# Weight check streamed through the experts, and two layer openings moved into the steps before them

**Profile.** One profiled execution on the slowest core, in us unless ns is written; L12 is line 12 of the kernel. 1 busy time (PEld: TensorE's weight loads), 2 busy tenths in 40 slices (PEclk: granted clock), 3 DMA queues, 4 the chain that ended last, 5 costly groups with the idle time before them and its releaser, 6 DMA issues. The chain is left out here.

```text
span 1353.5 us, 39636 instructions
## 1 busy us (share of the span) xinstructions
PE 1219.1 (90%) x13671; PEld 808.1 (60%) x13671; DVE 1063.2 (79%) x2968; ACT 925.2 (68%) x1280; POOL 537.6 (40%) x743
## 2 busy tenths in 40 slices
PE   2699999999996899985899999999669999999998
PEld 1455555555553677773555555555347878787776
DVE  3799999999965788755899999999357777777763
ACT  0388888888893555541787888787637666767665
POOL 1333333333321232213334333344335565656553
PEclk7699999999998999997899999999869999999999
DMA  3411111111001111102000000000000000000000
GB/s 91 157 38 36 35 35 35 35 35 35 27 10 47 43 35 31 27 18 95 12 15 12 16 12 15 12 12 16 3 1 1 16 15 8 15 8 15 8 15 25
DMA packets 44749, 37.80 MB, mean 28 GB/s; under 512 B 5008, under 2 KB 43472, under 8 KB 44144
## 3 DMA queue, kind: packets, MB, share of 16 engines
q1 hardware_dynamic: 44656, 36.56, 9.8%
HBM read 32.21 MB, written 4.34 MB: 27 GB/s over the span
## 5 line engine op out<-in xcount | busy, mean ns | idle before, releaser
L2111 ACT ACTIVATE a_probs<-psum_all 128x1024 f32<-128x1024 f32 x256 | 248.2, 1022 | 86.5 <-PE psum_all L2026 86.4
L562 ACT ACTIVATE probs<-psum_all,biases 128x1024 f32<-128x1024 f32 x256 | 272.5, 1112 | 37.7 <-PE psum_all L473 36.2
L2457 PE MATMUL psum_all<-ffn_hi,weights_r 128*128 128x512 f32 x704 | 285.9, 406 | 8.7 <-POOL ffn_lo L2417 5.3
L2457 PE MATMUL psum_all<-ffn_lo,weights_r 128*128 128x512 f32 x704 | 279.7, 397 | 0.0
L2417 POOL TENSOR_TENSOR ffn_lo<-ffn_full,ffn_hi 128x512 fp32r<-128x512 f32 x144 | 188.8, 1319 | 126.6 <-ACT ffn_hi L2542 86.8
L2457 PEld LDWEIGHTS psum_all<-ffn_hi,weights_r 128*128 128x128 f32 x704 | 134.2, 191 | 50.2 <-DVE ffn_full L2672 9.5
L2457 PEld LDWEIGHTS psum_all<-ffn_lo,weights_r 128*128 128x128 f32 x704 | 134.7, 191 | 26.6
L2040 PE MATMUL psum_all<-a_probs,vpad 128*32 128x256 f32 x2048 | 137.5, 386 | 2.3 <-DVE a_sums L2264 2.3
L486 PE MATMUL psum_all<-probs,vpad 128*32 128x257 f32 x2048 | 138.0, 387 | 0.7 <-ACT probs L562 0.3
L2554 ACT ACTIVATE ffn_full<-psum_all,scales 128x512 f32<-128x512 f32 x128 | 88.2, 689 | 68.9 <-PE psum_all L2457 68.7
L2417 DVE TENSOR_TENSOR ffn_lo<-ffn_full,ffn_hi 128x512 fp32r<-128x512 f32 x64 | 55.3, 864 | 79.8 <-ACT ffn_hi L2557 79.8
(11 more groups left out here) (226 smaller groups left out, 2628.8 us busy)
## 6 DMA issues: line engine op xcount, KB each, us to landing
a_mod_gate<-modulation_table SPq DMA_DIRECT2D x64, 128.0 KB, 2.9
X<-in_x SPq DMA_DIRECT2D x32, 128.0 KB, 2.9
a_mod_norm<-modulation_table SPq DMA_DIRECT2D x32, 128.0 KB, 3.0
f<-in_f SPq DMA_DIRECT2D x2, 2048.0 KB, 10.1
e_mod_norm<-modulation_table SPq DMA_DIRECT2D x32, 128.0 KB, 2.9
out<-X SPq DMA_DIRECT2D x16, 256.0 KB, 2.3
e_gates<-modulation_table SPq DMA_DIRECT2D x32, 64.0 KB, 2.9
weights<-in_h SPq DMA_DIRECT2D x2, 1024.0 KB, 7.5
```

Of the source, the lines that this page charges most:

```text
L562: nc.scalar.activation(probs[:, c % 4, :, :, 0:T].rearrange("p r k q -> p (r k) q"), SC[c % 2].rearrange("p (a q) -> p a q", q=T), ACT.Tan ...
L2111: nc.scalar.activation(probs[:, c % 4, :, :, :].rearrange("p r k q -> p (r k q)"), SC[c % 2], ACT.Exp, scale=float(np.float32(1.0) / np.sq ...
L2457: ins = nc.tensor.matmul(dst, weights[:, w0:w0 + P], part[layer][:, k, :], start=first and i == 0, stop=last and i == len(parts) - 1)
```

**Starting point.**

| what | value |
|---|---|
| median of 3 runs | 1354.55 us (1353.51 to 1354.78) |
| the profiled execution's own time | 1355.31 us |
| its span | 1353.5 us |
| PE busy | 1219.1 us (90%) |
| DVE busy | 1063.2 us (79%) |
| ACT busy | 925.2 us (68%) |
| POOL busy | 537.6 us (40%) |

**Reference program.**

```python
h = _layernorm(x) * (1 + cb) + sb
x = x + gb * _L0_ffn_ref(h, controller, f1, bias, f2)      # 32 experts, hard choice by group of 32 tokens
...
h = _layernorm(x) * (1 + ca) + sa
q, k, v = split_heads(h @ Wq + bq), split_heads(h @ Wk + bk), split_heads(h @ Wv + bv)
q, k = _rope(q), _rope(k)
probs = softmax(einsum('bhqd,bhkd->bhqk', q, k) / sqrt(D_K))
x = x + ga * (einsum('bhqk,bhkd->bhqd', probs, v) @ Wo + bo)
...
h = _layernorm(x) * (1 + cb) + sb
h = silu(tlin(h, w1, s1)) * tlin(h, w2, s2)                 # 128 -> 512, tlin(x, w, s) = (x @ w.T) * s
h = gelu(tlin(h, h1, s3)); h = gelu(tlin(h, h2, s4))        # 512 -> 512, exact gelu
x = x + gb * tlin(h, w3, s5)                                # 512 -> 128
```

**Modification.** The check of the weights no longer reads the copy in SBUF that the feed-forward uses. Its 5632 columns are loaded a second time in 22 pieces of 256 columns during the experts, one piece a step, and each is rounded by ScalarE, subtracted by GpSimd and summed by ScalarE; the flag is made in the experts' last steps. In the second attention ScalarE only rounds the weights. The first sequence's normalization, transposes, projection, rotation and splitting, and the second sequence's normalization and transposes, move into the experts' last chunk, so the attention's pipeline starts at step -1. The padding of the value tiles moves from a block of its own to GpSimd's first steps of the attention. The feed-forward's scales, the first tile's normalization, transposes, modulation and splitting, and the second tile's normalization and transposes move into the attention's last two or three steps. The two setup blocks between the stages are gone. The moved functions keep their bodies; they are called as following[...], opening[...] and ffn_opening[...] with the engine as an argument.

```diff
@@ experts_0
+            def load_piece(k):
+
+                if 0 <= k < len(pieces):
+                    wait(sp, piece_summed, k - 1)
+                    sp.dma_start(piece[k % 2][:, :], pieces[k]).then_inc(piece_loaded[k % 2], 16)
...
+                if m == NCHUNK - 1:
+                    if s == 4:
+                        following["turn"](pe, 0)
+                    if s == 5:
+                        following["project_qk"](pe, 0, 0)
+                    if s == 6:
+                        following["turn"](pe, 1)
+                if m == NCHUNK - 1 and s == 5:
+                    wait(pe, worst_done, 1)
+                    nc.tensor.matmul(bank[7][0:1, 0:P], worst[:, :], ident[:, :], start=True, stop=True).then_inc(worst_turned, 1)
...
+            def round_piece(k):
+
+                wait(act, piece_loaded[k % 2], 16 * (k // 2 + 1))
+                wait(act, piece_compared, k)
+                nc.scalar.copy(piece_r[:, :], piece[k % 2][:, :]).then_inc(piece_rounded, 1)
+
+            def sum_piece(k):
+
+                wait(act, piece_compared, k + 1)
+                nc.scalar.activation(piece[k % 2][:, :], piece[k % 2][:, :], ACT.Abs,
+                                     accum_out=lost_sums[:, k:k + 1]).then_inc(piece_summed, 1)
...
+                if 0 <= i - 2 < len(pieces):
+                    sum_piece(i - 2)
+                if 0 <= i - 1 < len(pieces):
+                    round_piece(i - 1)
...
+            def compare_piece(k):
+
+                wait(pool, piece_rounded, k + 1)
+                nc.gpsimd.tensor_tensor(piece[k % 2][:, :], piece[k % 2][:, :], piece_r[:, :].bitcast(F32),
+                                        ALU.subtract).then_inc(piece_compared, 1)
...
+                if m == NCHUNK - 1:
+                    if s == 2:
+                        following["norm"](pool, 0)
+                    if s == 4:
+                        following["norm"](pool, 1)
+                    if s == 5:
+                        following["rotate"](pool, 0)
+                if 0 <= i - 1 < len(pieces):
+                    compare_piece(i - 1)
...
+                if m == NCHUNK - 1:
+                    if s == 4:
+                        following["norm_a"](dve, 1)
+                    if s == 5:
+                        following["norm_b"](dve, 1)
+                    if s == 6:
+                        following["cosines"](dve, 0)
+                    if s == 7:
+                        following["high"](dve, 0, 0)
...
+                if m == NCHUNK - 1:
+                    if s == 2:
+                        following["norm_a"](dve, 0)
+                    if s == 3:
+                        following["norm_b"](dve, 0)
+                    if s == 4:
+                        following["turned_out"](dve, 0, 0)
+                    if s == 5:
+                        following["add_biases"](dve, 0)
+                    if s == 6:
+                        following["rotated"](dve, 0)
+                if i == len(pieces) + 2:
+                    wait(dve, piece_summed, len(pieces))
+                    nc.vector.tensor_reduce(worst[:, :], lost_sums[:, :], AX.X, ALU.max).then_inc(worst_done, 1)
+                if m == NCHUNK - 1 and s == 6:
+                    wait(dve, worst_turned, 1)
+                    nc.vector.tensor_reduce(total[:, :], bank[7][0:1, 0:P], AX.X, ALU.max).then_inc(total_done, 1)
+                if m == NCHUNK - 1 and s == 7:
+                    wait(dve, total_done, 1)
+                    nc.vector.tensor_scalar(sbuf["exact_weights"][:, :], total[:, :], EXACT_BELOW, None, ALU.is_le)
+            following["low"](dve, 0, 0)
@@ attention_1_bounded
-        stepped(eng, -3, B + 1, 4, 12, step)
-
-    round_piece, compare_piece, sum_piece = weight_check(nc, dram, sbuf)
+        stepped(eng, -1, B + 1, 4, 12, step)
...
+                    elif b in (B - 1, B):
+                        ffn_opening["turn"](pe, b - (B - 1))
...
-                round_piece(act, b)
-            if isinstance(b, int) and b >= B:
-                for i in range(2 * (b - B), 2 * (b - B) + 2):
-                    sum_piece(act, i)
+                round_weights(act, b)
...
+            elif b == B - 1:
+                ffn_opening["norm"](pool, 0)
+            elif b == B:
+                ffn_opening["low"](pool, 0)
+                ffn_opening["norm"](pool, 1)
...
+            if isinstance(b, int) and b == -1:
+                padding(1)
...
-            if isinstance(b, int) and B - 3 <= b <= B:
-                for i in {B - 3: (0,), B - 2: (1,), B: (2, 3)}.get(b, ()):
-                    compare_piece(pool, i)
-
+
+        def padding(i):
+            v = vpad[i]
+            nc.gpsimd.memset(v[:, :, :, :], 0.0).then_inc(zeroed, 1)
+            pool.wait_ge(zeroed, i + 1)
+
+            for a in range(2):
+                last = nc.gpsimd.memset(v[:, :, a:H:2, 16 * a + HD:16 * a + HD + 1], 1.0)
+            last.then_inc(ones_done, 1)
+
+        padding(0)
...
+            if isinstance(n, int) and n < 2:
+                dve.wait_ge(ones_done, n + 1)
...
+            elif b in (B - 1, B):
+                ffn_opening["norm_a"](dve, b - (B - 1))
...
+            elif b in (B - 1, B):
+                ffn_opening["norm_b"](dve, b - (B - 1))
...
+            elif b == B - 1:
+                ffn_opening["scales_out"](dve)
+                ffn_opening["modulate"](dve, 0, True)
@@ ffn_1
-        turn(0)
         for m in range(KH):
             gates(0, m)
-        turn(1)
...
-        norm(0)
-        low(0, 0, 0)
-        norm(1)
...
-        norm_a(0)
-        norm_b(0)
-        modulate(0)
-        norm_a(1)
-        norm_b(1)
@@ adaln_program
+        check_pieces = [ins[k][:, lo:lo + CHECK] for k, n in (("w1", HID), ("w2", HID), ("h1", KH * HID), ("h2", KH * HID), ("w3", KH * D))
+                        for lo in range(0, n, CHECK)]
...
-                with ExitStack() as first:
-                    attention_1_setup(nc, first, dram, sbuf, psum)
...
-            with ExitStack() as first:
-                ffn_1_setup(nc, first, dram, sbuf, psum)
```

More of the change, by code:

```diff
@@ L915, in experts_0 @@
     unread = sb("unread", [P, 1])
+    pieces = dram["check_pieces"]
+    piece = [sb(f"piece{i}", [P, CHECK]) for i in range(2)]
+    piece_r, lost_sums = sb("piece_r", [P, CHECK], F32R), sb("lost_sums", [P, len(pieces)])
+    worst, total = sb("worst", [P, 1]), sb("total", [1, 1])
+    piece_loaded = [sem(f"piece_loaded{i}") for i in range(2)]
+    piece_rounded, piece_compared, piece_summed = map(sem, ("piece_rounded", "piece_compared", "piece_summed"))
+    worst_done, worst_turned, total_done = map(sem, ("worst", "worst_turned", "total"))
     tie_parts, part_rows = sb("tie_parts", [P, GT], BF16), sb("part_rows", [P, P], BF16)
@@ L1638, in scalar @@
         for i in range(PIECES):
-            round_piece(act, i)
-        for i in range(PIECES):
-            sum_piece(act, i)
+            round_weights(act, i)
     def gpsimd(pool):
@@ L1683, in gpsimd @@
         stepped(pool, 0, B - 1, 1, 14, step)
-        for i in range(PIECES):
-            compare_piece(pool, i)
+        ffn_opening["gpsimd"](pool)
     def vector(dve):
@@ L1844, in step @@
                 residual(b - 1, 1 - p)
+        for v in vpad:
+            last = nc.vector.memset(v[:, :, :, :], 0.0)
+        last.then_inc(zeroed, 1)
+        nc.vector.memset(sbuf["a1"]["maxstack"][:, :, :].bitcast(F32), 0.0)
+        nc.vector.tensor_copy(sbuf["ident_r"][:, :], sbuf["ident"][:, :])
+        dve.wait_ge(zeroed, 1)
+        for v in vpad:
+            for a in range(2):
+                last = nc.vector.memset(v[:, :, a:H:2, 16 * a + HD:16 * a + HD + 1], 1.0)
+        last.then_inc(zeroed, 1)
+        dve.wait_ge(zeroed, 2)
         if with_max:
@@ L1970, in tensor @@
     def tensor(pe):
[L1971 to L1987, removed]
         def project_v(n, p):
@@ L2308, in step @@
             if there(b + 2):
-                low(b + 2, p)
+                opening["low"](dve, b + 2, p)
+            elif b == B - 1:
+                ffn_opening["scales_out"](dve)
+                ffn_opening["modulate"](dve, 0, True)
         every(dve, step)
     return {"sync": sync, "tensor": tensor, "scalar": scalar, "gpsimd": gpsimd, "vector": vector}
-def attention_1_setup(nc, ctx, dram, sbuf, psum):
-    vpad = sbuf["vpad1"]
-    zeroed = dram["semaphores"].enter_context(nc.semaphore("s1_zeroed"))
-    with nc.Block() as block:
-        @block.gpsimd
-        def _(pool):
-            for v in vpad:
-                last = nc.gpsimd.memset(v[:, :, :, :], 0.0)
-            last.then_inc(zeroed, 1)
-            pool.wait_ge(zeroed, 1)
-            for v in vpad:
-                for a in range(2):
-                    nc.gpsimd.memset(v[:, :, a:H:2, 16 * a + HD:16 * a + HD + 1], 1.0)
-            nc.gpsimd.memset(sbuf["a1"]["maxstack"][:, :, :].bitcast(F32), 0.0)
-        @block.vector
-        def _(dve):
```

(113 more changed lines are left out.)

330 lines of the change are left out of this document (162 added, 168 removed).

**Estimate beforehand.** TensorE was taken to set the pace in the steady stages, with the change acting where it idles; -13 + 3 - 14 - 4 + 4 = -24 us gave 1330.5 us, range 1319 to 1343 us.

**Effect.** Faster: a run takes 1.1% less time than it did.

The changed kernel took 1340.86 us (median of 4 runs, 1336.42 to 1343.15) against 1354.03 us before (median of 4 runs): a ratio of 0.9894, 95% interval 0.9871 to 0.9917. It is 13 us faster, where 24 us had been forecast; the time lies in the forecast's range of 1319 to 1343 us, near its upper end.

What follows compares the result with a forecast made beforehand.

Steps and rivals of the forecast that it cites:

- First hand-over: Experts to second attention, 24.1 us from last residual to first scores: minus 13 us, with 8.8 and roughly 2 us staying.
- Work moved into the experts' last chunk: The attention's preparing work enters the experts' last chunk, where TensorE and VectorE are partly idle: 3 us charged.
- Second hand-over: Second attention to feed-forward, 18.7 us from last residual to first product: minus 14 us, including about 4 us longer last steps.
- the entry into the block: Start of the feed-forward's block after the second attention: stays in the hand-over at about 1 us.
- The check's long GpSimd subtractions gone from the attention: Second attention: two VectorE additions no longer lengthened by GpSimd subtractions, 2 us each, minus 4 us.
- The streamed check: 22 pieces in the experts, 13 us on GpSimd that may hold VectorE; a third of it charged, plus 4 us.
- The way to slower that was named: Experts: pieces hold VectorE fully (13 us), ScalarE's passes stand in its queue (22 us); about 1362 us, chance of slower 0.04.

**Why the prediction was right about the direction and too high about the size.**

The forecast was 24 us faster; the first comparison showed 13 and a second one of the same kernel 16.5. The main cause of the gain is that the two hand-overs got shorter: from the last residual of the experts to the first scores of the second attention 24.1 us shrank to 10.7, and from the last residual of the attention to the first product of the feed-forward 18.7 us shrank to 3.8. The main cause of its being smaller than forecast is the check of the weights, streamed in pieces through the experts' first nine steps, which cost 9.8 us. With the stream nine steps later and all else as changed, the kernel took 1328.1 us instead of 1337.78, 26 us faster than before.

- First hand-over, forecast 13 us saved, with 8.8 us of the last preparing step and 2 us of entry left: right. 13.4 us were measured, and 10.65 us are left. With the attention's opening alone put back the gap grew from 11.4 us (in a second execution) to 21.2 us and the kernel took 1347.46 us, 9.7 more.
- Work moved into the experts' last chunk, forecast 3 us: with it taken out the chunk was 1.2 us shorter. But in the first profile that chunk was 9.1 us longer than before the change, and 6.4 us of that were its second product at half clock (13.93 us, granted clock 0.50); another execution of the same kernel did it in 7.40 us at 1.00, and its chunk was 1.0 us longer than before the change. Executions of the first kind were not in the sum.
- Second hand-over, forecast 14 us net: 10.7 us were measured. The last steps grew by 4.2 us, as forecast (4), because the normalization and modulation stand ahead of the last sums in VectorE's order. The term that was mis-sized is the entry into the block, "about 1 us": TensorE had nothing left to do there, and 3.8 us passed from the last residual to the first product. Before the change the scales and the normalization stood in the same stretch, so an entry of this length could have run beside them without showing. With the opening put behind the last step, the kernel was 8 us slower.
- The check's long GpSimd subtractions gone from the attention, forecast 4 us: 5.2 us. Before, two VectorE additions beside them took 3.54 and 3.66 us, the subtractions 3.19 and 3.68; without the subtractions each addition takes 0.68 us. The Trainium skill ("SBUF — State Buffer", section "SBUF: two separate sides") says that VectorE with two inputs in SBUF and GpSimd take a shared pair of ports by turns, each for a whole instruction; these rows agree with it: both additions ended 0.5 to 0.6 us after the subtraction beside them.
- The streamed check, forecast 4 us as a third of GpSimd's 13 us: 9.8 us, and this was the step that failed, in size and in mechanism. It was argued from VectorE being held by GpSimd, while ScalarE, half idle, was said to have room. The runs show the opposite, although a piece took GpSimd 0.73 us and not the 0.58 us that had been scaled down from the long subtractions. ScalarE stood 5.20 us for the first piece, whose load was issued behind fourteen others, and TensorE, which needs ScalarE's next copy, worked 0.15 of 4 us; and in each of the eight steps that have no earlier chunk's work beside them ScalarE's sum, accumulator read and rounding put the copies 3.84 us apart instead of 3.35. These two parts make 9.3 of the 9.8 us. Busy time was the wrong measure: an in-order engine that is half idle still has no room at the point where its next operation is the one all wait for. It was also read at 520 to 540 us, where an earlier chunk's work keeps TensorE busy 18.59 of 20 us. In the first steps, at 444 to 448 us, TensorE was busy 3.14 of 4 us before the change and stood 0.46 us for ScalarE's copy, and with the change it stood 1.33 us for it. With the stream three steps later no load was waited for and exactly the steps with a sum and a rounding in them were 3.84 us long; with it nine steps later the first steps were 3.35 us long again, and 21 pieces beside an earlier chunk's work delayed the last choice of slots (VectorE's last operation of this kind in the experts) by 0.8 us in all.
- The way to slower that was named (22 us of ScalarE's passes and 13 us of GpSimd) came true in a small part only: 4 us of passes in the first steps, and no loss to GpSimd that can be seen there. With the stream nine steps later, 14 us more of GpSimd's work went with at most 1.8 us more of VectorE's in 124 us.

The sum with the measured terms of the first profile: +9.8 (experts up to the last choice) +9.1 (last chunk) -13.4 (first hand-over) -1.1 (attention) -14.9 (second hand-over) -1.5 (feed-forward) = -12.0 us, and 0.25 us from an earlier start of the experts, against -12.2 us of span. That the time lay within the forecast's range of 1319 to 1343 us was in part luck: the term of the streamed check had the wrong mechanism, and two of the first four runs took 1343.07 and 1343.15 us.

What stays open: what decides in which executions TensorE's clock falls ahead of the last chunk's second product. Nothing was run that fills the pauses before it.

**What to carry to other kernels.**

Ask of work that is spread over a pipeline not which engine has idle time but at which place of its order the operation goes: behind the last copy of a step is in front of the next step's first. Start it where the other work hides it, here nine steps later, and see that its first load is issued well before the first step that waits for it. And when an opening is moved out of a hand-over, count what the hand-over itself takes once nothing runs beside it.

**What the runs showed of the hardware.**

- The entry into the feed-forward's block, with all its operands ready, took TensorE 3.40 us with the change and 3.84 us with the opening put behind the last step, with nothing in the trace that ended the wait but issue. The Trainium skill ("Runtime: NRT & Kernel Launch", section "Instruction fetch mechanics") says that a taken branch to code outside the fetched pages waits for a fetch; the block is chosen by a branch, but no run here shows whether that is the reason.
- The same kernel did the same 256 small products in 13.93 us and in 7.40 us in two executions, at granted clocks of 0.50 (1.2 GHz) and 1.00 (2.4 GHz), after TensorE had been busy 2.67 and 3.48 us of the 5 us from 600 to 605 us. The Trainium skill ("TensorE: Matmul & The Clock Gate", section "What's actually happening") says that "the default state is throttled, and activity releases the throttle"; both executions agree with that, since the clock was the lower one where TensorE had done less; no run here varied that work by itself.
- The reading of ScalarE's accumulator is an operation of its own, 0.20 us beside a sum of 0.43 us over 256 columns.
